# A graph-attention layer: ScalarE's order in both stages, two copies on VectorE, bounce stores on SP, scatter rows fetched in pairs of blocks

### What is the reference?

```python
h = jnp.maximum(_layernorm(x), 0.0)
residual = h                                   # inside the layer
y = _layernorm(h, ln1_g, ln1_b)
q, k, v = y @ Wq + bq, y @ Wk + bk, y @ Wv + bv
e = edge_attr @ We
alpha = jnp.sum(q[tgt] * (k[src] + e), axis=-1) / math.sqrt(C)   # per head
ex = jnp.exp(alpha - segment_max(alpha, tgt)[tgt])
a = ex / (segment_sum(ex, tgt)[tgt] + 1e-8)
agg = segment_sum(a * (v[src] + e), tgt)
o1 = agg @ Wp + bp + residual
o = gelu(_layernorm(o1, ln2_g, ln2_b) @ W1 + b1, approximate=False) @ W2 + b2
return x + o + o1
```

### What was edited?

GpSimd no longer stores the gathered blocks: SP does, in its own in-order queue, one behind each node block and then one behind seven of every eight edge steps. Rows to scatter are fetched two blocks at a time (16 columns instead of 8). In the node stage the transposed chunks 2 and 3 are copied by VectorE instead of ScalarE, and ScalarE's ReLUs 2 and 3 of a block move behind the next roots. In an edge step ScalarE's target ReLUs move from ahead of the roots to the end of the step, and the exponentials go ahead of the node copy.

```diff
+            def keep_block(b):                      # sp, was pool
+                g = b % GR
+                sp.wait_ge(gathered[g], 16 * XT * (b // GR + 1))
+                if b:
+                    sp.wait_ge(ends_stored, 16 * b)
+                sp.dma_start(ends[:, b * XT:(b + 1) * XT, :], G[g][:, :, :])\
+                    .then_inc(ends_stored, 16)
...
+            keep_block(0)
+            keep_block(1)
             for d in range(NB - DR):
                 load_nodes(d + DR)
                 store_nodes(d)
+                if d != NB // 2:
+                    keep_block(d + 2 if d < NB // 2 else d + 1)
             store_nodes(NB - 4)
+            keep_block(NB - 3)
...
+            kept = NB + 1
+            for s in range(B + 2):
+                step(s, s % 2, x=s + 4 < B, ea=s + 3 < B, full=s + 3 < FULL_EA,
+                     targets=s < B, rows=s >= 2, states=s < B)
+                if s % 8 and kept < B:
+                    keep_block(kept)
+                    kept += 1
...
-            gather_block(0)
-            for b in range(1, B):
+            for b in range(B):
                 gather_block(b)
-                keep_block(b - 1)
-            keep_block(B - 1)
...
+            FR = XT // ET
+
+            def fetch_rows(f):
+                g = f % GR
+                z = min((f + 1) * FR, B)
+                pool.wait_ge(rows_stored, 16 * z)
+                if f >= GR:
+                    pool.wait_ge(scattered[g], 16 * XT * (f // GR))
+                else:
+                    pool.wait_ge(ends_stored, 16 * B)
+                pool.dma_start(G[g][:, 0:(z - f * FR) * ET, :], edge_rows[:, f * XT:z * ET, :])\
                     .then_inc(rows_in[g], 16)
...
             for i in range(-2, NB):                 # scalar, nodes
                 nodes_roots(i)
-                relus_next = i + 2 < NB
-                if relus_next:
+                if -1 <= i < NB - 1:
+                    nodes_relu(i + 1, 2)
+                    nodes_relu(i + 1, 3)
+                if i + 2 < NB:
                     nodes_relu(i + 2, 0)
                 if i >= 0:
                     turned_chunk(i, 0)
                     turned_chunk(i, 1)
-                if relus_next:
+                if i + 2 < NB:
                     nodes_relu(i + 2, 1)
                 if i >= 0:
                     gelu(i, 0)
-                    turned_chunk(i, 2)
                     gelu(i, 1)
-                    turned_chunk(i, 3)
                     gelu(i, 2)
                     gelu(i, 3)
-                if relus_next:
-                    nodes_relu(i + 2, 2)
-                    nodes_relu(i + 2, 3)
...
                     turned_sums(s)                  # scalar, edge step
-                if whole or s + 3 < B:
-                    relus(s + 3, 1 - par, 1)
                 if whole or s > -3:
                     roots(s, par, whole)
                     if nxt:
                         for h in range(2):
                             turned_ends(b, h)
+                if whole or 0 <= s + 1 < B:
+                    exps(s + 1)
                 if whole or s >= 1:
                     turned(s - 1)
-                if whole or 0 <= s + 1 < B:
-                    exps(s + 1)
                 if nxt and (whole or s > -3):
                     for h in range(2):
                         queries(b, h)
                 if whole or s >= 1:
                     mlp(s - 1)
+                if whole or s + 3 < B:
+                    relus(s + 3, 1 - par, 1)
...
+            def nodes_turned(d, c):                 # vector
+                dve.wait_ge(z_T[c], d + 1)
+                if d:
+                    dve.wait_ge(hid_mm[c], d)
+                dve.tensor_copy(z2T[:, c, :], tp[c % 2][:, :]).then_inc(z_ev[c], 1)
...
                 if i >= 0:
                     nodes_bias(i)
+                if i >= 1:
+                    nodes_turned(i - 1, 2)
+                    nodes_turned(i - 1, 3)
+                if i >= 0:
                     nodes_second(i)
```

More of the change, by code:

```diff
@@ L429, in _ @@
             store_nodes(NB - 3)
+            keep_block(NB - 2)
             store_nodes(NB - 2)
+            keep_block(NB - 1)
             store_nodes(NB - 1, tail=True)
+            keep_block(NB)
             def step(s, par, x=True, ea=True, full=True, targets=True, rows=True, states=True):
@@ L447, in _ @@
             load_ends(3, 1)
[L448 to L460, removed]
+            kept = NB + 1
[5 more added lines that the diff above has]
+                    kept += 1
+            assert kept == B
         @block.gpsimd
@@ L509, in _, with scatter_block @@
             last_row = pool.to_reg(N - 1)
[L511 to L516, removed]
-                    .then_inc(rows_in[g], 16)
[L519 to L523, removed]
+            FR = XT // ET
[8 more added lines that the diff above has]
+                pool.dma_start(G[g][:, 0:(z - f * FR) * ET, :], edge_rows[:, f * XT:z * ET, :])\
+                    .then_inc(rows_in[g], 16)
+            def scatter_block(f):
+                g = f % GR
+                pool.wait_ge(rows_in[g], 16 * (f // GR + 1))
+                for j in range(f * XT, min((f + 1) * XT, EPP)):
                     pool.indirect_dma_start(
                         out, bass.IndirectOffsetOnAxis(ap=scati[:, j:j + 1], axis=0),
-                        G[g][:, t, :], None, bounds_check=last_row, oob_is_err=False)\
+                        G[g][:, j - f * XT, :], None, bounds_check=last_row, oob_is_err=False)\
                         .then_inc(scattered[g], 16)
+            NF = -(-B // FR)
             fetch_rows(0)
-            for b in range(1, B - 1):
-                fetch_rows(b)
-                scatter_block(b - 1)
+            for f in range(1, NF - 1):
+                fetch_rows(f)
+                scatter_block(f - 1)
             pool.wait_ge(state_stored[0], 16 * (B // 2 + 1))
@@ L543, in _ @@
                 .then_inc(f_in, 16)
-            fetch_rows(B - 1)
-            scatter_block(B - 2)
-            scatter_block(B - 1)
+            fetch_rows(NF - 1)
+            scatter_block(NF - 2)
+            scatter_block(NF - 1)
             pool.wait_ge(f_row, 1)
@@ L551, in _ @@
             for g in range(GR):
-                pool.wait_ge(scattered[g], 16 * ET * len(range(g, B, GR)))
+                pool.wait_ge(scattered[g], 16 * sum(len(range(f * XT, min((f + 1) * XT, EPP)))
+                                                 for f in range(g, NF, GR)))
             pool.wait_ge(f_out, 16)
@@ L1330, in _ @@
             step(-3, 1, nx=1, whole=False)
+            nodes_turned(NB - 1, 2)
+            nodes_turned(NB - 1, 3)
             nodes_out(NB - 1)
```

### What did one profiled run look like?

One profiled execution on the slowest core, in us unless ns is written; L12 is line 12 of the kernel. 1 busy time (PEld: TensorE's weight loads), 2 busy tenths in 40 slices (PEclk: granted clock), 3 DMA queues, 4 the chain that ended last, 5 costly groups with the idle time before them and its releaser, 6 DMA issues.

```text
span 1726.2 us, 26136 instructions
## 1 busy us (share of the span) xinstructions
PE 1221.0 (71%) x6932; PEld 971.9 (56%) x6932; DVE 1249.9 (72%) x3986; ACT 1210.6 (70%) x2805; POOL 1266.2 (73%) x1287
## 2 busy tenths in 40 slices
PE   0177666677766676888787878787787777877851
PEld 0044444444444455777676767676676666766740
DVE  2566665666666546788888888888888888888853
ACT  0477887777788756677777777777777777777640
POOL 4777777777777777777777776777777778754464
PEclk9987878888888788788989898988989988888985
DMA  2535555544555434444444444344333333333221
GB/s 56 124 102 145 148 146 148 143 123 138 138 148 147 139 106 122 115 132 140 127 127 128 128 134 147 123 132 128 118 120 117 116 121 117 120 122 108 72 95 29
DMA packets 105173, 210.94 MB, mean 122 GB/s; under 512 B 29226, under 2 KB 41487, under 8 KB 101987
## 3 DMA queue, kind: packets, MB, share of 16 engines
q1 hardware_dynamic: 56296, 136.41, 25.4%
q0 software_dynamic: 48816, 73.87, 16.4%
HBM read 110.55 MB, written 103.51 MB: 124 GB/s over the span
## 4 chain that ended last, share of the span: by engine, by line
PE 36%; ACT 30%; DVE 23%; issue 7%; SPq 2%; DMA 1%; POOL 1%; DVEq 1%; ACTq 0%; POOLq 0%
PE tp L583 14%; ACT DO L807 8%; DVE rec L1266 7%; ACT aug_d L879 5%; DVE xst L1119 4%; ACT L863 3%; ACT L887 3%; PE hid_ps L599 3%; DVE hid L1246 3%; PE k_ps L599 3%; PE v_ps L607 2%; PE res_ps L607 2%; PE tp L724 2%; ACT L816 2%; ACT z2eT L899 2%
## 5 line engine op out<-in xcount | busy, mean ns | idle before, releaser
L524 POOL DMA_INDIRECT out<-G,scati x392 | 424.8, 1084 | 121.7 <-issue 118.4
L485 POOL DMA_INDIRECT G<-in_x,srci x392 | 387.6, 989 | 138.1 <-issue 119.1
L485 POOL DMA_INDIRECT G<-in_x,dstg x392 | 392.5, 1001 | 119.5 <-issue 119.5
L807 ACT ACTIVATE DO<-DX,dnm,drs 128x64 f32<-128x64 f32 x800 | 272.4, 428 | 21.3 <-DVE dnm L1082 21.3
L583 PE MATMUL tp<-ident,z 128*128 128x128 f32 x400 | 81.8, 358 | 198.4 <-DVE z L1088 198.4
L583 PEld LDWEIGHTS tp<-ident,z 128*128 128x128 f32 x400 | 67.9, 191 | 239.0 <-DVE z L1088 173.1
L583 PE MATMUL tp<-ident,aug_d 128*65 128x128 f32 x392 | 91.4, 376 | 78.6 <-ACT aug_d L887 78.4
L724 PE MATMUL tp<-ident,rec 128*128 128x128 f32 x196 | 39.7, 333 | 121.6 <-DVE rec L1266 121.6
L734 PEld LDWEIGHTS res_ps<-wp,DO 128*128 128x128 f32 x784 | 114.9, 230 | 17.4 <-ACT DO L909 14.9
L734 PE MATMUL res_ps<-wp,DO 128*128 128x64 f32 x784 | 118.4, 316 | 0.9
L1266 DVE TENSOR_TENSOR_SCAN rec<-factors,hid 128x1024 f32<-128x1024 f32 x49 | 112.4, 2295 | 7.2 <-DVE hid L1258 1.8
(11 more groups left out here) (279 smaller groups left out, 3361.9 us busy)
## 6 DMA issues: line engine op xcount, KB each, us to landing
states<-rec SPq DMA_DIRECT2D x49, 528.0 KB
ends<-G POOLq DMA_DIRECT2D x49, 512.0 KB
X<-ends SPq DMA_DIRECT2D x49, 512.0 KB
DX<-in_x SPq DMA_DIRECT2D x48, 512.0 KB, 7.0
out<-OUTS SPq DMA_DIRECT2D x96, 256.0 KB
XD<-ends SPq DMA_DIRECT2D x49, 256.0 KB, 2.7
edge_rows<-OUTE SPq DMA_DIRECT2D x49, 256.0 KB
G<-edge_rows POOLq DMA_DIRECT2D x49, 256.0 KB
```

The costliest lines, as they stand in the source:

```text
L485: pool.indirect_dma_start(G[g][:, t, :], None, x, bass.IndirectOffsetOnAxis(ap=table[:, j:j + 1], axis=0))\
L524: pool.indirect_dma_start(out, bass.IndirectOffsetOnAxis(ap=scati[:, j:j + 1], axis=0), G[g][:, t, :], None, bounds_check=last_row, oob_is ...
L807: ins = act.activation(DO[d % DR][:, t, :], DX[d % DR][:, t, :], ACT.Relu, bias=dnm[par][:, t:t + 1], scale=drs[par][:, t:t + 1])
```

### How fast was the old version?

| | before |
|---|---|
| median of 3 runs | 1732.11 us (1728.81 to 1732.56) |
| the profiled execution's own time | 1727.94 us |
| its span | 1726.2 us |
| busy PE / VectorE / ScalarE / GpSimd | 1221.0 / 1249.9 / 1210.6 / 1266.2 us |
| mean granted TensorE clock | 0.85 |

### What was expected?

GpSimd's scatters, starting only after SP's last bounce store behind edge step 26, were taken to end the kernel: 1228 + 543 + 22 + 12 = 1805 us, or about 1770 at quiet pace; predicted 1778 us, range 1700 to 1808.

### Faster or slower?

New time over old: 1.0348, so slower.

The changed kernel takes 1791.55 us (median, 1788.33 to 1792.29) against 1731.42 us before: ratio 1.0348, 95% interval 1.0331 to 1.0364. The profiled execution took 1788.33 us, its span is 1786.6 us, and the mean granted TensorE clock is 0.827 (0.85 before).

What follows compares the result with a forecast made beforehand.

Steps and rivals of the forecast that it cites:

- Main cause: GpSimd's scatter queue ends the kernel, since SP issues the last bounce store, block 48, only behind edge step 26; slower 0.68.
- Start of the scatters: GpSimd: scan 26 at 1217.81 us plus 2.3 us of scan, stores and landing; scattering starts near 1228, not 1078.
- Length of the scatters: GpSimd: 392 x 1.084 + 118.4 = 543 us of scatters, plus 25 fetches of about 0.9 us each, 22 us.
- the pace of undisturbed scatters: GpSimd: at 1.27 to 1.30 us per scatter, as in quiet stretches, the kernel ends at about 1770 us.
- busy sum: GpSimd's scatters by the busy stretch: 1228 + 543 + 22 + 12 = 1805 us as the kernel's end.
- Edge step: ScalarE's chain: about 2.6 us leave but come back through moved ReLUs and the second query copy; step stays 20.2 to 20.6 us.
- Node stage: Two copies leave ScalarE, but VectorE then waits for PE's transposes before its second statistics; taken as even.
- Merged fetches: GpSimd's fetches of rows to scatter, two blocks at a time, give back only about 22 us.

### Why was the prediction right, and where its terms were off?

The forecast was 1778 us, slower, range 1700 to 1808; measured were 1791.55 us.

- **Main cause: the bounce stores' schedule makes the scatters start late, and the scatter queue then ends the kernel.** This was forecast and is shown. SP issued the last bounce store behind edge step 26, GpSimd waited 56.1 us for it, and the 392 scatters ran without a wait for a row from 1218.6 to 1776.3 us, 112 us past the last scan. With SP's stores on this schedule and the paired fetch alone, compute being unchanged, the kernel took 1796.42 us against 1730.36. With nothing but the rule "not behind every eighth step" removed, the changed kernel took 1754.26 instead of 1791.55 us; with the stores back on GpSimd, 1752.31. No cost of the issuer itself is seen between these two, 1754.26 and 1752.31 us. The Trainium skill says in DMA: Bandwidth & Descriptors, "Issuing engines are not separate DMA queues", that all issuers' transfers run on the same 16 engines and another issuer saves only sequencer time. These two runs agree.
- **Start of the scatters: forecast 1228, measured 1218.6 us.** The terms missed in both directions. The first scan came 27 us sooner, because the node stage, taken as even, ended 32 us sooner. The 26 steps from there to step 26 were 0.5 us longer each (21.02 against 20.52 us), 13 us. From the scan of step 26 to the first scatter it took 14.6 us where the forecast had 10.2.
- **Length of the scatters: the mis-sized term, and a forecast close partly by luck.** The prediction had 543 us of scatters plus 22 us of fetches, which made 1805 us, and beside it about 1770 us as the end by the pace of undisturbed scatters, 1.27 to 1.30 us each. Its 1778 comes out of neither sum and leans to the one that came out further off. First to last scatter took 557.7 us, near the busy sum of 565 us. While edge steps ran beside them the scatters came 1.41 us apart on average, fetches left out, and only after 1680 us were they 1.28 us apart. With 1218.6 + 565 + 12 = 1796 the busy sum would have been 4 us off.
- **Edge step: forecast 20.2 to 20.6 us, measured 20.97.** It was right that the time taken from ahead of the roots comes back through the second query copy and the ReLUs moved to the step's end (VectorE now waits 2.31 us for them). What the sum left out is PE. Its projection of 16 matmuls stands in PE's order ahead of the transposes of the ends. Before, the roots came later than the projection, which does not show among the longest pieces of the chain that ended last from 700 to 1600 us; with no ReLUs ahead of the roots, the projection became what the transposes waited for. In the step at 1165 us of the changed kernel ScalarE was ready at 1167.05 and PE began at 1168.41. The Trainium skill, PSUM — Partial Sum Buffer, "Engine vs sequencer instructions", says that matmuls start and complete in program order; the trace agrees, for no transpose of the ends begins ahead of the projection's last matmul at 1168.2. The projection also ran slower: from 700 to 1600 us a matmul of it took 404 ns on average against 317 before, PE stood idle 3.3 us ahead of it for the scan where it had been 2.5 us (means of 42 and 44 steps), and the granted clock of the stretch fell from 0.87 to 0.82. Both new orders with the bounce stores and the fetches as before took 1741.43 us, and the new node order alone 1697.72: the new edge order costs 43.7 us. Undoing it in the changed kernel brought the step back to 20.26 us.
- **Node stage: "even" was wrong.** With the node order alone the kernel took 1697.72 against 1729.37 us. The prediction weighed VectorE's new wait for PE's transposes (4.52 and 1.84 us in the block looked at), but not that PE itself would wait less. Before, ScalarE's roots of a block, VectorE's work on them and the first transposes followed one another while PE stood idle; after, ScalarE goes from the roots straight to ReLUs that need nothing of them. PE's idle time in the node stage, before the first and after the last two lines (all 25 blocks: busy us, mean ns, idle before and releaser):

```profile
L583 PE MATMUL tp<-ident,z 128*128 128x128 f32 x400 | 81.8, 358 | 198.4 <-DVE z L1088 198.4
```

```profile
L589 PE MATMUL tp<-ident,z 128*128 128x128 f32 x400 | 76.7, 332 | 96.0 <-DVE z L1091 96.0
L605 PE MATMUL hid_ps<-z2T,w1bd 128*128 128x512 f32 x100 | 63.8, 724 | 59.8 <-ACT z2T L827 59.8
```

  The longest idle stretch of a block is cut in two (7.24 us before, 3.12 and 1.73 to 2.00 us after), and 198.4 us of waits became 155.8. The granted clock from 200 to 500 us rose as well (0.78, 0.81 and 0.83 in the three windows of 100 us before, 0.88, 0.86 and 0.86 after), but the gain does not lie there by these rows: from 100 to 600 us PE was busy 0.233 us per matmul before (340.64 us, 1463 matmuls) and 0.240 after (374.07 us, 1556). No run separates the moved ReLUs from the moved copies.
- **Merged fetches: that they give back 22 us while scatters are the limit, no run isolates.** Where the edge steps hold the rows back, pairs go with a loss: with both new orders and the stores on GpSimd it was 1752.31 us with pairs and 1741.43 with single blocks (SP's edge steps written out in the first and in loops in the second).

The ledger, from medians: node order -31.7, edge order +43.7, pairs and SP's written-out steps +10.9, SP as issuer behind every step +2.0 (within the intervals), leaving out every eighth step +37.3. They add up to 1791.55 - 1729.37 = 62.2, as each is the difference of two neighbours in one row of kernels. The order of the terms matters: once the scatters set the end, both new orders together are worth only 1796.42 - 1791.55 = 4.9 us.

### What carries over to other kernels?

When the issue of a transfer moves into another engine's in-order queue, ask behind which instruction the last one now stands, and who waits for that one: here the schedule of the last one counted, and no cost of the issuer was seen. A queue that had slack sets the end as soon as its start slips further than its slack: the scatters had 57 us of waits for rows before; a start 57 us later left 47.7 us of such waits, a start 140 us later left none and held up the end. When instructions leave a chain, follow the next engine's own program order before counting the gain, and look where the moved ones land.

### What did the runs show of the hardware?

- Scatters of 128 rows each were issued 1.28 us apart as a rule in the changed kernel. Up to 1680 us, beside the edge steps, 18 of 320 took over 2 us (up to 3.0) and the mean distance was 1.41 us; after 1680 us none of 72 took over 1.5 us and the mean was 1.28.
- The same 16 projection matmuls came at two durations, and the granted clock goes with them. In the kernel before, one step had them at 3.51 us at a granted clock of 0.50 (the 1.2 GHz level) and the next at 2.00 us at 1.00 (2.4 GHz), after nearly the same idle time of PE (2.54 and 2.64 us):

```profile
1140.00 3.51 PE L734 MATMUL res_ps<-wp,DO 128*128 128x64 f32 x16
...
1160.34 2.00 PE L734 MATMUL res_ps<-wp,DO 128*128 128x64 f32 x16
```

  From 700 to 1600 us 30 of 42 projections seen whole took 2.00 us before, and 12 took 3.0 us or more. In the kernel after, with 3.3 us of idle time ahead of each, none of 41 took 2.00 us: 35 took 3.5 to 3.7 and 6 took 2.5 to 2.6. In its step with a projection from 1165.10 that took 3.52 us the clock was 0.50; an estimate from these rows is that a projection of 2.00 us would have ended at 1167.10, just when ScalarE was ready (1167.05). So the projection's place in PE's order cost time there because of the lower clock.
